# Own tokens from two DMA queues, epsilon on GpSimd, maxima by a DRAM line, a shorter warm-up and a new step order in an eight-core attention and expert kernel

**Trace summary.** One profiled execution on the slowest core, in us unless ns is written; L12 is line 12 of the kernel. 1 busy time (PEld: TensorE's weight loads), 2 busy tenths in 40 slices (PEclk: granted clock), 3 DMA queues, 4 the chain that ended last, 5 costly groups with the idle time before them and its releaser, 6 DMA issues.

```text
span 168.4 us, 2897 instructions; the slowest of 8 cores (167.1 to 168.4 us)
## 1 busy us (share of the span) xinstructions
PE 163.2 (97%) x1046; PEld 122.1 (73%) x1046; DVE 149.0 (89%) x259; ACT 133.0 (79%) x147; POOL 16.1 (10%) x24
## 2 busy tenths in 40 slices
PE   6999999989999999999999999999999999999993
PEld 6988787753376745888677867667854878888993
DVE  1779999999999999999999799999999977999624
ACT  3068999999999978999979898789789999954000
POOL 4304700420440000000000000000000000000000
DMA  4989930000000960000000001500005000000002
GB/s 84 132 290 335 172 52 0 0 0 0 6 0 0 251 253 0 0 0 0 0 4 0 0 4 41 208 0 2 0 4 216 33 0 4 2 0 4 0 4 62
DMA packets 5438, 9.10 MB, mean 54 GB/s; under 512 B 432, under 2 KB 3504, under 8 KB 4912
## 3 DMA queue, kind: packets, MB, share of 16 engines
q1 hardware_dynamic: 5424, 8.91, 20.0%
HBM read 8.65 MB, written 0.26 MB: 53 GB/s over the span
## 4 chain that ended last, share of the span: by engine, by line
PE 77%; DVE 10%; DMA 5%; ACT 5%; issue 1%; SPq 1%; DVEq 0%
PE ring L263 15%; PE ring L265 14%; PE ring L264 14%; PE pvb L371 9%; PE ring L449 6%; DMA acc<-phi 5%; PE ring L357 3%; PE bank L390 2%; PE pvb L449 2%; PE bank L403 2%; PE bank L392 2%; PE bank L391 2%; DVE probs L724 1%; DVE W_sb L665 1%; ACT LT L495 1%
## 5 line engine op out<-in xcount | busy, mean ns | idle before, releaser
L565 ACT ACTIVATE E<-ring 128x1024 f32<-128x1024 f32 x56 | 56.4, 1030 | 6.4 <-PE ring L265 6.1
L740 DVE SCALAR_TENSOR_TENSOR acc<-E,acc 128x1024 f32<-128x1024 f32 x48 | 58.4, 1221 | 3.0 <-ACT E L565 1.0
L263 PE MATMUL ring<-phi_h,xT_h 128*128 128x512 f32 x112 | 45.5, 406 | 0.0
L265 PE MATMUL ring<-phi_h,xT_l 128*128 128x512 f32 x112 | 43.8, 391 | 0.0
L264 PE MATMUL ring<-phi_l,xT_h 128*128 128x512 f32 x112 | 43.7, 390 | 0.0
L558 ACT ACTIVATE probs<-ring 128x1024 f32<-128x1024 f32 x32 | 31.1, 1029 | 2.6 <-PE pvb L371 1.5
L263 PEld LDWEIGHTS ring<-phi_h,xT_h 128*128 128x128 f32 x112 | 21.0, 188 | 9.4 <-issue 2.7
L265 PEld LDWEIGHTS ring<-phi_h,xT_l 128*128 128x128 f32 x112 | 21.0, 188 | 4.6
L264 PEld LDWEIGHTS ring<-phi_l,xT_h 128*128 128x128 f32 x112 | 21.1, 188 | 3.8
L371 PE MATMUL pvb<-probs,V 128*32 128x512 f32 x128 | 16.2, 601 | 0.0
L449 PE MATMUL ring<-y,LT 128*128 128x129 f32 x96 | 13.2, 275 | 0.0
(11 more groups left out here) (130 smaller groups left out, 224.5 us busy)
## 6 DMA issues: line engine op xcount, KB each, us to landing
W_sb<-W SPq DMA_DIRECT2D x4, 1024.0 KB, 6.7
W_sb<-x_rest SPq DMA_DIRECT2D x7, 256.0 KB, 7.0
acc<-phi SPq DMA_DIRECT2D x4, 256.0 KB, 7.8
y<-b SPq DMA_DIRECT2D x4, 256.0 KB, 9.7
x<-x_own SPq DMA_DIRECT2D x2, 128.0 KB, 2.6
out<-x SPq DMA_DIRECT2D x4, 64.0 KB, 1.6
work<-wq_t SPq DMA_DIRECT2D x1, 192.0 KB, 5.0
wp<-wp_t SPq DMA_DIRECT2D x1, 64.0 KB, 7.8
```

Source lines behind the costliest of these rows:

```text
L263: nc.tensor.matmul(dst, st_h, mv_h, start=True, stop=False)
L265: return nc.tensor.matmul(dst, st_l, mv_h, start=False, stop=True)
L565: nc.scalar.activation(E[:, d % E_RING, :], src, ACT.Exp).then_inc(ring_read, 1)
L740: nc.vector.scalar_tensor_tensor(out=dst, in0=E[:, d % E_RING, :], scalar=MOST, in1=dst, op0=ALU.min, op1=ALU.add).then_inc(sum_out, 1)
```

**Starting point.**

- time, median of 3 runs: 170.84 us (170.15 to 172.43)
- profiled execution: its own time: 170.17 us
- profiled execution: span of the slowest core: 168.4 us (cores 167.1 to 168.4)
- TensorE matmul busy: 163.2 us (97%)
- VectorE busy: 149.0 us (89%)
- ScalarE busy: 133.0 us (79%)
- GpSimd busy: 16.1 us (10%)
- chain that ended last: TensorE 77%, VectorE 10%, DMA 5%, ScalarE 5%

**Task.**

```python
def _L0_attn_ref(x, w_qkv, w_proj):          # x: (8, 512, 128), 16 heads of 8
    q, k, v = ...                            # x @ w_qkv.T, by heads
    q, k = _rms_norm(q), _rms_norm(k)
    attn = softmax(einsum('bhnd,bhmd->bhnm', q, k) * scale, axis=-1)
    y = einsum('bhnm,bhmd->bhnd', attn, v)
    Vn = v / maximum(norm(v), NORM_EPS)
    y = y - sum(y * Vn, axis=-1, keepdims=True) * Vn
    return ... @ w_proj.T

def _L0_ffn_ref(x, phi, W, b):               # phi: (128, 64, 32)
    logits = einsum('bmd,dnp->bmnp', x, phi)
    dispatch = softmax(logits, axis=0)                       # over the 8 batches
    combine = softmax(logits.reshape(bsz, m, n * p), axis=-1)  # over 2048 slots
    slots = einsum('bmd,bmnp->bnpd', x, dispatch)
    y = einsum('bnpd,nde->bnpe', slots, W) + b
    return einsum('bnpd,bmnp->bmd', y, combine)

xn = layernorm(x)
x = x + _L0_attn_ref(xn, ...) + _L0_ffn_ref(xn, phi, W, b)
```

**Change tried.** The second half of the own tokens is loaded from ScalarE's DMA queue, ahead of its table load, and no longer behind the first half on SyncE's. The epsilon of the layer norm is added on GpSimd, which then takes the power, and not on VectorE. The first phi chunk comes in two halves, split and used half by half; each phi chunk is contiguous in DRAM, and its low parts are all made on VectorE (chunks 2 and 3 were made on GpSimd). The row maxima go to all partitions through a line in DRAM (one DMA out, one broadcast DMA in, one reordering copy on ScalarE) and no longer through four diagonal matrices on VectorE, eight matmul passes on TensorE and a copy on VectorE. The warm-up has 10 matmuls, not 16, and the list of steps is in a new order with three warm steps as before; the first two of them, which stood between the first transposes and the first products, stand elsewhere.

```diff
-WARM_UP, FILLERS = 16, 3
+WARM_UP, FILLERS = 10, 3
...
 PLAN_TEXT = """
-    stats0 norm0 wq xT0 phi0 stats1 phi1 warm0 warm1 qkv0 stats2 norm1 qkv1 L0 norm2 qkv2 L1 qkv3 rmsA phi2 phi3
-    L2 stats3 xT1 L3 xT2 rmsB L4 norm3 L5 rmsC split0 values L6 D0 D1 xT3 split1 stats4 D2 stackT0 stats5
-    stackT1 L7 stackT2 D3 stackT3 D4 norm4 A0 warm2 A1 norm5 A2 A3 xT4 D5 A4 pv0 stats6 pv1 A5 A6 xT5 norm6 A7
...
+    stats0 norm0 wq xT0 stats1 qkv0 phi0 phi1 stats2 qkv1 norm1 phi2 qkv2 L0 qkv3 L1 norm2 L2 values stats3 rmsA
+    xT1 norm3 phi3 L3 rmsB warm0 xT2 L4 L5 D0 rmsC split0 D1 xT3 split1 stats4 D2 stats5 L6 stackT0 stackT1 L7
+    stackT2 norm4 stackT3 norm5 stats6 D3 warm1 A0 A1 D4 xT4 stats7 A2 A3 D5 own pv0 pv1 A4 A5 D6 xT5 norm6 A6
...
 """
...
+            def spread_maxima():
+                read_done(sp, ("maxT", 0))
+                sp.dma_start(max_line, row_max[:]).then_inc(line_out, 16)
+                sp.wait_ge(line_out, 16)
+                sp.dma_start(max_read, max_line.rearrange("p t -> (p t)").unsqueeze(0).to_broadcast([P, NT])).then_inc(max_in, 16)
+
+            sp.dma_start(x[:, 0:2], x_own.rearrange("(p t) c -> p t c", t=TT)[:, 0:2]).then_inc(x_in[0], 16)
             sp.dma_start(wq_raw, wq_t).then_inc(wq_in, 16)
+            for half in range(2):
+                sp.dma_start(phi_raw[:, half * CW // 2:(half + 1) * CW // 2], phi_first[half]).then_inc(first_in[half], 16)
             for k in range(OTHERS):
-                if k < CH:
-                    sp.dma_start(phi_raw[:, k * CW:(k + 1) * CW], phi[:, k * CW:(k + 1) * CW]).then_inc(phi_in[k], 16)
+                if 0 < k < CH:
+                    sp.dma_start(phi_raw[:, k * CW:(k + 1) * CW], phi_other[k - 1]).then_inc(phi_in[k], 16)
                 sp.dma_start(x_stage[:, k], x_rest[k].rearrange("(p t) c -> p t c", t=TT)).then_inc(rest_in[k], 16)
...
-            def maxima_to_all(step):
...
-                for t in range(TT):
-                    last = nc.tensor.matmul(dst[:, t * P:(t + 1) * P], ones[:], diag[:, t, :], start=True, stop=True)
-                last.then_inc(bank_filled, 1)
...
+            def maxima_by_tile():
+                act.wait_ge(max_in, 16)
+                copy(max_all.rearrange("q (t p) -> q t p", t=TT), max_read.rearrange("q (p t) -> q t p", t=TT)).then_inc(max_turned, 1)
...
+            act.dma_start(x[:, 2:TT], x_own.rearrange("(p t) c -> p t c", t=TT)[:, 2:TT]).then_inc(x_in[1], 16)
             nc.scalar.preload_act_table_set("natural_log_exp_and_others")
...
-                dve.wait_ge(aggr_out, (n + 1) * TT)
-                nc.vector.tensor_scalar(mean_var[:, n, :, 1], mean_var[:, n, :, 1], LN_EPS, None, ALU.add).then_inc(eps_out, 1)
...
-                for t in range(TT):
-                    nc.vector.tensor_scalar(diag[:, t, :], ident[:], row_max[:, t:t + 1], None, ALU.mult).then_inc(diag_out, 1)
-
-            def maxima_copy(step):
-                src = bank_full(step)
-                nc.vector.tensor_copy(max_all, src).then_inc(bank_read, 1)
...
-                if name == "phi" and n < CH // 2:
+                if name == "phi":
                     phi_low(n)
...
+                gp.wait_ge(aggr_out, (n + 1) * TT)
+                nc.gpsimd.tensor_scalar(mean_var[:, n, :, 1], mean_var[:, n, :, 1], LN_EPS, None, ALU.add).then_inc(eps_out, 1)
                 gp.wait_ge(eps_out, n + 2)
                 nc.gpsimd.tensor_tensor(rstd[:, n, :], mean_var[:, n, :, 1], minus_half[:], ALU.pow).then_inc(rstd_out, 1)
...
-                if name == "phi" and n >= CH // 2:
-                    phi_low(n)
```

More of the change, by code:

```diff
@@ L72 @@
 PLAN_TEXT = """
-    stats0 norm0 wq xT0 phi0 stats1 phi1 warm0 warm1 qkv0 stats2 norm1 qkv1 L0 norm2 qkv2 L1 qkv3 rmsA phi2 phi3
-    L2 stats3 xT1 L3 xT2 rmsB L4 norm3 L5 rmsC split0 values L6 D0 D1 xT3 split1 stats4 D2 stackT0 stats5
-    stackT1 L7 stackT2 D3 stackT3 D4 norm4 A0 warm2 A1 norm5 A2 A3 xT4 D5 A4 pv0 stats6 pv1 A5 A6 xT5 norm6 A7
[L76 to L82, removed]
+    stats0 norm0 wq xT0 stats1 qkv0 phi0 phi1 stats2 qkv1 norm1 phi2 qkv2 L0 qkv3 L1 norm2 L2 values stats3 rmsA
+    xT1 norm3 phi3 L3 rmsB warm0 xT2 L4 L5 D0 rmsC split0 D1 xT3 split1 stats4 D2 stats5 L6 stackT0 stackT1 L7
+    stackT2 norm4 stackT3 norm5 stats6 D3 warm1 A0 A1 D4 xT4 stats7 A2 A3 D5 own pv0 pv1 A4 A5 D6 xT5 norm6 A6
+    A7 max1 pv2 D7 D8 xT6 norm7 A8 A9 max2 pv3 D9 yT0 D10 xT7 D11 warm2 A10 A11 pv4 A12 D12 D13 pv5 A13 A14 max3
+    D14 D15 A15 max4 max5 D16 D17 max6 pv6 A16 max7 A17 pv7 disp0 D18 D19 low0 D20 D21 D22 disp1 D23 yT1 D24 D25
+    low1 disp2 maxT D26 D27 D28 slots0 A18 A19 D29 D30 maxB D31 D32 D33 squares pv8 A20 A21 Y0 D34 D35 A22 disp3
+    low2 sub0 A23 pv9 pv10 y0 low3 D36 D37 pv11 A24 A25 yT2 Y1 sub1 D38 D39 disp4 D40 A26 A27 slots1 D41 A28 A29
+    pv12 y1 low4 pv13 A30 sub2 A31 disp5 Y2 D42 D43 pv14 sub3 pv15 D44 D45 yT3 low5 D46 D47 D48 D49 comb0 comb1
+    Y3 D50 D51 fin D52 slots2 disp6 D53 D54 AOT D55 tail C0 y2 C1 low6 C2 proj C3 disp7 low7 slots3 comb2 C4 y3
+    comb3 C5 C6 out C7
 """
@@ L108 @@
 RING = {s: k for k, s in enumerate(s for s in PLAN if s[0] in ("L", "A", "D"))}
-BANK_WORK = [s for s in PLAN if s[0] in ("xT", "qkv", "stackT", "Y", "slots", "y", "maxT", "maxB", "AOT", "proj")]
+BANK_WORK = [s for s in PLAN if s[0] in ("xT", "qkv", "stackT", "Y", "slots", "y", "maxT", "AOT", "proj")]
 BANKS = {s: k for k, s in enumerate(BANK_WORK)}
@@ L120, in bank_before, with program @@
     return BANK_WORK[same[-1]] if same else None
-def program(nc, x_own, x_rest, wq_t, wp_t, phi, W, b, out):
+def program(nc, x_own, x_rest, wq_t, wp_t, phi_first, phi_other, W, b, out):
     ctx = ExitStack()
@@ L141, in program @@
         disp_l = nc.alloc_sbuf_tensor_at("disp_l", [P, 2, TT, CW], F32R, offset=at_acc)
-        ident, ident16, ones = sb("ident", [P, P]), sb("ident16", [P, P], F16), sb("ones", [P, P])
+        ident, ident16 = sb("ident", [P, P]), sb("ident16", [P, P], F16)
         x = sb("x", [P, TT, C])
@@ L168, in program @@
         inv_Z = sb("inv_Z", [P, TT])
+        max_line = nc.dram_tensor("max_line", (P, TT), F32, kind="Internal").ap()
         AO = work[:, 0]
         AOT = dx[:, 0].rearrange("p t c -> p (t c)")
-        diag = top[:, 1].rearrange("p (t m) -> p t m", t=TT)
-        max_all = top[:, 0]
+        max_all, max_read = top[:, 0], top[:, 1]
         xn_h, xn_l = xn_split[:, 0], xn_split[:, 1]
@@ L189, in program @@
         wq_in, wp_in, bias_in = sem("wq_in"), sem("wp_in"), sem("bias_in")
-        phi_in = [sem(f"phi_in{c}") for c in range(CH)]
+        first_in, phi_in = [sem("first_in0"), sem("first_in1")], [sem(f"phi_in{c}") for c in range(CH)]
         rest_in = [sem(f"rest_in{j}") for j in range(OTHERS)]
         W_in = [sem(f"W_in{c}") for c in range(CH)]
+        line_out, max_in, max_turned = sem("line_out"), sem("max_in"), sem("max_turned")
         stored = sem("stored")
@@ L204, in program @@
         squared_out, lnms_out, guess_out = sem("squared_out"), sem("lnms_out"), sem("guess_out")
-        sum_out, top_out, rmax_out, diag_out = sem("sum_out"), sem("top_out"), sem("rmax_out"), sem("diag_out")
+        sum_out, top_out = sem("sum_out"), sem("top_out")
         vv_out, fin_out, invZ_out, total_out = sem("vv_out"), sem("fin_out"), sem("invZ_out"), sem("total_out")
@@ L234, in _ @@
         def _(sp):
-            for pair in range(2):
-                ts = slice(2 * pair, 2 * pair + 2)
-                sp.dma_start(x[:, ts], x_own.rearrange("(p t) c -> p t c", t=TT)[:, ts]).then_inc(x_in[pair], 16)
+            def spread_maxima():
[4 more added lines that the diff above has]
+            sp.dma_start(x[:, 0:2], x_own.rearrange("(p t) c -> p t c", t=TT)[:, 0:2]).then_inc(x_in[0], 16)
             sp.dma_start(wq_raw, wq_t).then_inc(wq_in, 16)
+            for half in range(2):
+                sp.dma_start(phi_raw[:, half * CW // 2:(half + 1) * CW // 2], phi_first[half]).then_inc(first_in[half], 16)
             for k in range(OTHERS):
-                if k < CH:
-                    sp.dma_start(phi_raw[:, k * CW:(k + 1) * CW], phi[:, k * CW:(k + 1) * CW]).then_inc(phi_in[k], 16)
+                if 0 < k < CH:
+                    sp.dma_start(phi_raw[:, k * CW:(k + 1) * CW], phi_other[k - 1]).then_inc(phi_in[k], 16)
                 sp.dma_start(x_stage[:, k], x_rest[k].rearrange("(p t) c -> p t c", t=TT)).then_inc(rest_in[k], 16)
@@ L250, in _ @@
                     sp.wait_ge(dx_out, OTHERS)
-                else:
+                elif c == W_RING:
+                    spread_maxima()
+                if c >= W_RING:
                     sp.wait_ge(bank_filled, BANKS["y", c - W_RING] + 1)
@@ L316, in own_logits @@
                 pe.wait_ge(xTh_out, 1)
-                pe.wait_ge(phih_out, 2 * u // SUB + 1)
+                pe.wait_ge(phih_out, u + 1 if u < 2 else u // 2 + 2)
                 for n in range(2):
@@ L322, in own_logits @@
```

(55 more changed lines are left out.)

**Effect.** The kernel now needs 1.2% more time.

The changed kernel takes 172.42 us (median of 20 executions, 171.52 to 173.16) against 170.35 us before in the same comparison: 1.0117 times the time before, 95% interval 1.0098 to 1.0135. It is slower by about 2 us.

A forecast was written before the change was run, and what follows sets the result against it. The prediction took TensorE, busy for 97% of the span, to bound the kernel. Gains of 0.9 + 0.9 + 0.3 = 2.1 us, against 0.3 us for the pace, led to 169.0 us, range 166.9 to 171.2.

The forecast's parts named there:

- I count 0.3 us from the new order: Between 24 and 44 us, where TensorE lacks about 1 us of work, the new order was to gain 0.3 us.
- The head: At the kernel's start, a shorter warm-up and tokens ready at 6.8 us let transposes start sooner: about 0.9 us gained.
- The maxima: Eight matmul passes spreading row maxima leave TensorE's chain, replaced by a DRAM line off the path: 0.89 us gained.
- The pace: After the shorter warm-up TensorE may not yet be at full pace and stay slow longer: 0.3 us taken as loss.
- the strongest other side: TensorE slow until about 14 us, doubling some 3 us of products and own logits: about 172 us; no separate chance.

**Why the prediction was wrong.**

The forecast was 169.0 us, a gain of 2.1 us before a deduction of 0.3 us; the time was 172.4 us, a loss of 2.1 us. The main cause is the new order of steps. Put alone into the kernel before, it took 172.9 us, 1.0167 times the time before, with the granted clock at 1.00 on the 26 cores compared; with everything changed except the order, 22 cores at full clock took 167.5 us, 0.5 us less than before. In the changed kernel the cores took 168.4 us where the clock held and 169.7 us where it fell.

- **The step that failed: "I count 0.3 us from the new order."** It was a guess of a gain, taken from about 1 us of TensorE's idle time between 24 and 44 us. That idle time did shrink by 0.3 us on the slowest cores (19.33 us of work in these 20 us, against 19.03 us before), and no gain came of it. Measured, the order alone costs a core 2.7 us (168.0 to 170.7 us). The reasoning looked at which engine was full and not at what each step would wait for. TensorE takes its list in order, through a ring of three slots, so a step that comes earlier than its operand stops everything behind it. With the new order alone, and the warm steps (the dummy matmuls on the identity) left where they were, a core took 170.4 us, and TensorE worked 40.3 of the 42 us from 24 to 66 us, against 41.0 us before. So waits that show as idle time explain 0.7 us of this order's 2.4 us. Most of the rest lies in time that counts as busy, and its cause is open. Part of the loss is late: with only the steps after about 55 us in the new order a core took 169.1 us. Which steps lose it within the halves was not isolated.

- **The head, forecast at 0.9 us.** The shorter warm-up was to let the transposes start once the tokens are normalised, at 6.8 us. It did free TensorE early, and on the slowest cores the first products ran 1.1 us sooner (8.41 us against 9.52 us). But the core that the prediction read was one of two whose warm-up ended late (at 8.0 and 8.2 us; at 6.7 to 7.1 us on the other six), and over the eight cores the median gain is 0.5 us (8.5 to 8.0 us): the term was read too large. The tokens were ready later than the 6.8 us assumed, at 7.55 us on the slowest core: the first half landed later (the first statistics at 4.08 us, against 3.47 us before), probably because two loads were under way, and GpSimd now does two additions beside its two powers. And the head gained only where the clock held. With the long warm-up put back, the kernel took 172.0 us, not clearly less than 172.4 us, with cores at 169.3 us: 0.9 us more than the changed kernel's cores that kept the clock, 0.4 us less than those that lost it, and equal to their mean.

- **The maxima, forecast at 0.9 us.** The eight matmul passes that spread the row maxima left TensorE, as said. That the line in DRAM which replaces them would be off the path was wrong: its two transfers took 9.0 us, ScalarE stood 1.48 us before the copy and copied 1.11 us, and TensorE, which fills the ring that ScalarE reads, felt it at 97 us (four score matmuls in 0.92 us, not 0.39 us). The prediction looked at the first subtraction, some 20 us later, and not at the copy. Putting the matmuls back changed a core at full clock from 168.4 to 168.5 us. The gain is nil here.

- **The pace, taken at 0.3 us.** The danger was that TensorE stays at the slow pace until about 14 us, which the prediction named with 172 us as the strongest other side. The time came out there, but mostly for another reason: with the long warm-up, where 27 of 28 cores kept the clock, it was still 172.0 us. Nor did TensorE just stay slow. On the slowest core it ran at full pace first (a product in 0.34 us at 8.69 us) and slowed down after it (0.52 us at 11.00 us). In the profiled execution the clock fell to its lower level, 0.50, on seven of eight cores, for about 3 us on six of them and 7 us on one, after pauses of 0.2 to 0.7 us before and between the transposes and the first products. Core 0 had pauses of 0.25 to 0.5 us there and kept the clock, so what decides between the cores is open. Over all executions the cores with a fall took 1.3 us more than the others (169.7 against 168.4 us): on these cores the term was mis-sized by about 1 us. It hangs on the order as well: with the old order, which has twelve passes on the identity behind the transposes, the same short warm-up showed no fall on any of 22 cores. The Trainium skill, page "TensorE: Matmul & The Clock Gate", section "HAM oscillation — how this bites in real kernels", tells of a kernel whose waits for transfers, some 3 to 5 us between bursts of matmuls, throttle the engine again so that the next burst starts slowly. The trace shows such a fall, with 0.52 granted at 10 to 12 us, behind much shorter pauses.

- **What was right:** that TensorE bounded the kernel before (77% of its chain of waits; in the changed kernel it is 54%), and that 10 matmuls of warm-up would be too few once the warm steps behind the transposes are gone.

How the parts add up, per core: the rest of the change gives 0.5 us with the old order; the new order takes 0.9 us from a core whose clock holds (167.5 to 168.4 us) and 2.2 us from one whose clock falls (to 169.7 us). The two are not independent: with the new order the rest of the change is worth 2.3 us to a core at full clock (170.7 to 168.4 us). Two cores in three lose the clock, and the slowest of eight sets the time.

**What to carry to other kernels.**

A new order of steps in a kernel with in-order engines and a short ring is a change of its own, and was the largest here: run it alone, before it is bundled with small savings, and don't price it by the idle time that it could fill. Ask of dummy matmuls where they stand. Left out of full stretches they gave back 1.0 us on a core at full clock, half of their time; put back into the pause behind the transposes, with the long warm-up, they changed a core by only 0.3 us (170.7 to 170.4 us). In that pause they may also hold the clock, which no run shows by itself. A broadcast by two transfers removes compute, but the engine that takes its result in order must come to it later than both transfers together.

**What the hardware showed that was not expected.**

- The same instructions kept the clock on some cores and lost it on others within one execution: in the changed kernel's profiled one, core 0 showed 1.000 and core 6 0.980. A single core's trace would have told either story.
- The granted clock's column doesn't show the slow pace at the start. On core 1 of the kernel before, 6 passes of the warm-up ran between 3 and 4 us and 12 between 5 and 6 us, both under a clock of 1.00; the same 32 passes ended at 6.7 to 8.2 us on the eight cores.
- The line of 2 KB took 4.67 us to land in DRAM and its broadcast back 4.32 us. The Trainium skill, page "DMA: Bandwidth & Descriptors", section "Anatomy of one DMA — SWDGE (gpsimd) path", gives a fixed part of about 2.0 us to one transfer on GpSimd's path; for these two, issued by SyncE, more than twice that was measured for each, with its data.
- Pauses of 1.5 us in sum, in 12 us of TensorE's work in the middle of the kernel, were followed by a fall of the clock there too (0.83 on average in the 10 us after them, on core 0 with only the steps up to about 55 us in the new order). On core 6 of the same execution pauses of 1.3 us were not.
